# Four residual graph layers on eight cores: the second hypergraph row pipeline runs one step deeper, and the parts of the node-to-edge product are spread behind its late steps

## The chip, the cores and the metric

The kernel runs on the 8 cores of one Trainium2 chip, one graph of the batch per core. Nothing is exchanged between cores. The time is device microseconds of the slowest core. A span is the time from the first to the last instruction of one core in the profiled execution.

## The reference

For each graph, x has 1024 nodes with 256 features, and adj is 1024 x 1024 (sparse values, diagonal included). Four graph layers follow each other, each inside `x = layernorm(x + layer(x))`. The third is the one that the change touches:

```python
H = (adj != 0);  w = adj[0]                       # incidence, edge weights
Dn = 1 / (H @ w);  Be = 1 / H.sum(axis=nodes)
conv(x, W, b) = Dn * (H @ (Be * (H.T @ (x @ W.T)))) + b
h = layer_norm(relu(conv(x, W1, b1)), gamma, beta)   # 512 features
y = conv(h, W2, b2)                                  # 256 features
out = y + x
```

## The kernel before

All matrix products are made from pairs: each operand is split into a high part (a float32r cast, mostly on ScalarE, L757) and a low part (the difference, mostly on VectorE, L951), and a product is hi x hi + hi x lo + lo x hi, three matmuls per term (L457). 1024 nodes are 8 node tiles of 128. PSUM has 8 banks; `job_labels` lists the PE's jobs in the order in which they take a bank (`taken`), a job uses the bank at its place modulo 8, and `open_bank` waits until the job eight places earlier was read. `ended` is the order in which the jobs finish, by which one semaphore counts. Each engine runs its instructions in program order; the order is written out by hand on every engine.

The third layer runs in these stages. T: edge sums of the input, split as Q. Z: H times these edge sums, with features in partitions (L680), in four jobs (half of the nodes, half of the features); ScalarE casts Z to P_hi and VectorE subtracts to P_lo. Then the **row pipeline**, in steps s, over the node tiles t:

- h t (PE, six matmuls of 512 columns): the row tile times W1. VectorE scales it by the node weight and adds b1 into one of four stage slots (`rows_sum`, L1266), ScalarE applies the ReLU in place (L893), VectorE takes statistics (`rows_gather`, L1005; `moments`, L1015 and L1020), ScalarE the root (`root`, L778), VectorE the reciprocal (`invert`, L1030), POOL normalizes in place (L1435).
- hT t (PE, four transposes, L655): the normalized tile is transposed into a bank. ScalarE casts it to Q_hi (L757), VectorE subtracts to Q_lo (L951).
- y t (PE, twelve matmuls of 256 columns): hT t times W2. Two tiles share a bank; when both are done VectorE adds the row of beta W2 into ytmp (L1292), ScalarE casts that to P_hi, POOL subtracts to P_lo (L1447).
- T2 part n (PE, 16 matmuls of 256 columns): node tile n's share of the product from nodes to edges, H.T times y, over all 8 edge tiles. Part n needs y of its pair (`ylo_ready`).

In step s PE runs h s, hT (s - T_LAG) and y (s - Y_LAG), with T_LAG 3 and Y_LAG 4; there are 12 steps. Steps 0 and 1 lie inside the Z stage. h 4 to h 7 need the second half of Z, which VectorE splits after the statistics of row tile 1. After step 8 PE runs T2 part 0, after step 9 part 1, after step 10 parts 2 and 3, and behind step 11 parts 4 to 7. Then L2, the product from edges back to nodes, needs all of T2, scaled by ScalarE and VectorE.

The node weight of tile n (`node_weight`, L1217) is a sum over 1024 columns of slab times ytmp on VectorE; `weights_of_nodes(1)` (L1251 to L1253) inverts those of tiles 4 to 7 in three small instructions. Before, node weight 7 and this inversion stand ahead of the sum of row tile 2, although only row tiles 4 to 7 use them.

VectorE's order within a step is: sum of s, statistics of s - 1, split of hT, aggregate of s - 1, the y addition in every second step, reciprocal of s - 1. ScalarE's is: cast of hT, ReLU of s, root of s - 1, cast of y in every second step.

Of the kernel before, what the change touches and what calls it, by code (L numbers as in the profile page):

```python
# [31 lines left out]
NT = N // P  # L32
FC = F // P
HC = HID // P
HALF = N // 2
SLOTS = 4
# [6 lines left out]
W_L0, W_L1, W_L2A, W_L2B, W_L3 = 0, 2, 3, 5, 7  # L43
W_BETA = [W_L2B, W_L2B + 1]
W_ORDER = [W_L0, W_L0 + 1, W_L1, W_L2A, W_L2A + 1, *W_BETA, W_L3, W_L3 + 1, W_L3 + 2]
T_LAG, Y_LAG = 3, 4
STEPS = NT + Y_LAG
EARLY_H = 2
HTL_STAGES = range(HT_SLOTS * HALF // F, (HT_SLOTS + SLOTS) * HALF // F)
# [7 lines left out]
PAIRS = range(NT // 2)  # L57
# [36 lines left out]
def job_labels():  # L94

    taken, ended = [], []

    def job(*labels):
        taken.extend(labels)
        ended.extend(labels)  # L100

    job(*(("SX", t) for t in range(NT)))
    job(*(("L0", t) for t in range(NT)))
    taken += [*U_LABELS[:4], ("L1", 0), ("L1", 1)]
    ended += [*U_LABELS[:3], ("L1", 0), ("L1", 1), U_LABELS[3]]
    job(U_LABELS[4], ("beta", 0), ("L1", 2), ("L1", 3))
    job(*(("T", e) for e in range(NT)))
    taken += [("Z", h, f) for h in range(2) for f in range(FC)]
    ended += [("Z", 0, 0), ("Z", 0, 1)]
    for s in range(STEPS):  # L110
        if s == EARLY_H:
            ended += [("Z", 1, 0), ("Z", 1, 1)]
        if s < NT:
            job(("h", s))
        if 0 <= s - T_LAG < NT:
            job(("hT", s - T_LAG))
        if 0 <= s - Y_LAG < NT:
            (taken if (s - Y_LAG) % 2 == 0 else ended).append(("y", (s - Y_LAG) // 2))
        if s == NT:
            taken += [("T2", g) for g in PAIRS]  # L120
    ended += [("T2", g) for g in PAIRS]
    job(*(("L2", g) for g in PAIRS))
    job(*(("V", h, f) for h in range(2) for f in range(FC)))
    job(*(("X1", h, f) for h in range(2) for f in range(FC)))
    job(*(("A2", g) for g in PAIRS))
    job(*(("X2", h, f) for h in range(2) for f in range(FC)))

    job(*(("A3", g) for g in PAIRS))
    job(*(("L3 tile", t) for t in range(NT)))
    return taken, ended  # L130
# [57 lines left out]
def build(nc, x, xT, adj, adjT, diag, weights, rows, cols, eye, wrow, out):  # L188
    ctx = ExitStack()
    with ctx:  # L190
# [27 lines left out]
        P_hi = sb("P_hi", NT * TILE, F32R)  # L218
# [132 lines left out]
        def fmajor(t, h, f):  # L351

            return tiles_of(t, 4 * h, 4)[:, :, P * f:P * (f + 1)]
# [98 lines left out]
        def _(pe):  # L452
# [170 lines left out]
            def to_edges(kind, tiles):  # L623

                if tiles[0] == 0:
                    for g in PAIRS:
                        open_bank((kind, g))

                for n, e in [(n, e) for n in tiles if n < NT - 2 for e in range(NT)] + [(n, e) for e in range(NT) for n in tiles if n >= NT - 2]:
                    if e == 0 and n % 2 == 0:  # L630
                        pe.wait_ge(ylo_ready.sem, ylo_ready.at(n // 2))
                    label = (kind, e // 2)
                    done = n == NT - 1 and e % 2 == 1
                    product(psum(label)[:, F * (e % 2):F * (e % 2 + 1)], (slab[:, N * n + P * e:N * n + P * (e + 1)],), nm(P_hi, P_lo, n),
                            n == 0 and e % 2 == 0, n == NT - 1, (bank_done, label) if done else None)
# [33 lines left out]
            for h in range(2):  # L669
                for e in range(NT):  # L670
                    c = NT * h + e
# [15 lines left out]
            for s in range(EARLY_H, STEPS):  # L687
                rows_step(s)

                if s in (NT, NT + 1):  # L690
                    to_edges("T2", (s - NT,))
                elif s == NT + 2:
                    to_edges("T2", (2, 3))
            to_edges("T2", range(4, NT))
            for g in PAIRS:
                label = ("L2", g)
# [57 lines left out]
        def _(act):  # L754
# [5 lines left out]
            def hi_job(label, dst):  # L760
                act.wait_ge(bank_done.sem, bank_done.at(label))
                hi(label, dst, job_result(label))
# [118 lines left out]
            for f in range(FC):  # L881
                hi_job(("Z", 0, f), fmajor(P_hi, 0, f))
            for s in range(STEPS):
                if s == EARLY_H:
                    hi_job(("Z", 1, 0), fmajor(P_hi, 1, 0))
                    root(("h", (1,)))
                    hi_job(("Z", 1, 1), fmajor(P_hi, 1, 1))
                t = s - T_LAG
                if 0 <= t < NT:
                    hi_job(("hT", t), Q_hi[:, HALF * (t % SLOTS):HALF * (t % SLOTS + 1)])  # L890
                if s < NT:
                    act.wait_ge(psum_read.sem, psum_read.at(("h", s)))
                    nc.scalar.activation(slot(s % SLOTS), slot(s % SLOTS), ACT.Relu).then_inc(relu_ready.sem, relu_ready.one(("h", s)))  # L893
                if s == 0:
                    root(("h", (0,)))
                if EARLY_H <= s - 1 < NT:
                    root(("h", (s - 1,)))
                if 0 <= s - Y_LAG < NT and (s - Y_LAG) % 2:
                    g = (s - Y_LAG) // 2
                    act.wait_ge(psum_read.sem, psum_read.at(("y", g)))  # L900
                    hi(("y", g), tiles_of(P_hi, 2 * g, 2), split_tiles(ytmp[:, 2 * F * (g % 2):2 * F * (g % 2 + 1)]))
# [37 lines left out]
        def _(dve):  # L939
# [16 lines left out]
            def lo_job(label, h_, l_):  # L956
                lo(label, h_, l_, job_result(label))
# [315 lines left out]
            def rows_step(s):  # L1273

                normed = s - 1 if EARLY_H <= s - 1 < NT else None
                if s < NT:
                    rows_sum(s)
                if normed:
                    rows_gather(normed)
                if 0 <= s - T_LAG < NT:  # L1280
                    t = s - T_LAG
                    c = slice(HALF * (t % SLOTS), HALF * (t % SLOTS + 1))
                    lo_job(("hT", t), Q_hi[:, c], Q_lo[:, c])
                if normed:
                    moments(("h", (normed,)))
                if 0 <= s - Y_LAG < NT and (s - Y_LAG) % 2:
                    g = (s - Y_LAG) // 2
                    dve.wait_ge(bank_done.sem, bank_done.at(("y", g)))
                    dve.wait_ge(beta_read.sem, beta_read.at(("beta", 0)))
                    if g >= 2:  # L1290
                        dve.wait_ge(ylo_ready.sem, ylo_ready.at(g - 2))
                    nc.vector.tensor_tensor(ytmp[:, 2 * F * (g % 2):2 * F * (g % 2 + 1)].rearrange("p (t c) -> p t c", t=2), psum(("y", g))[:].rearrange("p (t c) -> p t c", t=2),  # L1292
                                            betaW[:].unsqueeze(1).to_broadcast([P, 2, F]), ALU.add).then_inc(psum_read.sem, psum_read.one(("y", g)))
                if normed:
                    invert(("h", (normed,)))
# [11 lines left out]
            invert(("h", (1,)))  # L1307
            lo_job(("Z", 1, 0), fmajor(P_hi, 1, 0), fmajor(P_lo, 1, 0))
            lo_job(("Z", 1, 1), fmajor(P_hi, 1, 1), fmajor(P_lo, 1, 1))
            node_weight(7)  # L1310
            weights_of_nodes(1)
            for s in range(EARLY_H, STEPS):
                rows_step(s)

            for h in range(2):
# [199 lines left out]
```

## Time and profile before

| what | value |
|---|---|
| time, median of 3 runs (range) | 255.61 us (255.03 to 256.25) |
| the profiled execution's own time | 253.4 us |
| its span, slowest core (all cores) | 251.6 us (249.9 to 251.6) |
| PE busy | 241.6 us, 96% of the span |
| VectorE (DVE) busy | 163.1 us, 65% |
| ScalarE (ACT) busy | 81.9 us, 33% |
| POOL busy | 28.7 us, 11% |
| chain that ended last, share on PE | 88% |

The page and all rows without another core's number are of core 4, the slowest. Starts are microseconds from the start of the span. In a timeline a row gives the start, the duration, engine and line, the operation, output<-inputs, and in brackets how long the engine was idle before and what ended that. Instructions of one engine overlap at their ends, so the next one can start before the recorded end.

### The profile page before, as it was taken

To read this page: it belongs to the slowest core of one execution; us is meant where nothing else is said; L and a number is where in the kernel's file an instruction comes from. 1 tells how busy PE (TensorE), PEld (TensorE's weight loads), DVE (VectorE), ACT (ScalarE), POOL (GpSimd) and SP (SyncE) were. 2 spreads that over 40 slices of the span, in tenths; PEclk is the share of its full clock that TensorE was granted. 3 is DMA by queue.
4 is the path that set the end of the run, shared out by engine and by line. 5 is a ranking of instruction groups with operands and counts; after the bars stand their busy time and mean duration, and the time that the engine had idled before them with its cause. 6 is when DMAs were issued, how large, how long until landed. Compare 5 with 4: busy or idle time off the path is not lost.

```text
span 251.6 us, 3930 instructions; the slowest of 8 cores (249.9 to 251.6 us)
## 1 busy us (share of the span) xinstructions
PE 241.6 (96%) x1514; PEld 217.9 (87%) x1514; DVE 163.1 (65%) x419; ACT 81.9 (33%) x172; POOL 28.7 (11%) x38
## 2 busy tenths in 40 slices
PE   8999999999999999949999999999999999999992
PEld 7689999889999988839899999978889888898892
DVE  2648998889998898897761697985045211153454
ACT  4659303346323511234531050112057122330000
POOL 0000000000000000112442200527400000000120
PEclk9999999999999999997999999999999999999998
DMA  6899999800112000000000000000000000000112
GB/s 137 306 290 314 284 330 333 274 24 3 44 39 87 0 3 0 0 0 0 3 1 3 0 0 3 0 3 0 0 0 3 0 0 1 4 0 0 44 43 83
DMA packets 9555, 16.71 MB, mean 66 GB/s; under 512 B 960, under 2 KB 4416, under 8 KB 9536
## 3 DMA queue, kind: packets, MB, share of 16 engines
q1 hardware_dynamic: 9536, 16.46, 21.0%
q8 instruction: 12, 0.20, 0.3%
q14 instruction: 7, 0.06, 0.1%
HBM read 15.41 MB, written 1.05 MB: 65 GB/s over the span
## 4 chain that ended last, share of the span: by engine, by line
PE 88%; DVE 6%; DMA 2%; ACT 2%; issue 1%; SPq 0%; DVEq 0%
PE banks L457 57%; PE banks L748 4%; PE banks L602 3%; PE banks L515 3%; PE banks L514 3%; PE banks L601 3%; PE banks L516 3%; PE banks L680 3%; PE banks L749 2%; DMA W_raw<-weights_dram 2%; PE banks L540 2%; PE banks L546 1%; PE banks L543 1%; DVE W_hi L1217 1%; PE banks L655 1%; DVE stats L1005 1%
## 5 line engine op out<-in xcount | busy, mean ns | idle before, releaser
L457 PE MATMUL banks<-A_hi,slab 128*128 128x512 f32 x128 | 40.0, 391 | 0.0
L457 PEld LDWEIGHTS banks<-A_hi,slab 128*128 128x128 f32 x128 | 24.0, 188 | 5.4 <-DVE slab L951 0.3
L457 PE MATMUL banks<-A_lo,slab 128*128 128x512 f32 x64 | 25.0, 390 | 0.0
L778 ACT ACTIVATE std<-mv,eps 128x2 f32<-128x2 f32 (+2 forms) x24 | 7.1, 296 | 52.3 <-DVE mv L1015 52.3
L951 DVE TENSOR_TENSOR slab<-ytmp,slab 128x512 fp32r<-128x512 f32 x8 | 5.5, 692 | 23.2 <-ACT slab L933 23.2
L1435 POOL TENSOR_SCALAR xres<-ytmp,negm,rstd 128x256 f32<-128x256 f32 x14 | 10.7, 772 | 85.3 <-DVE rstd L1030 85.3
L1435 POOL TENSOR_SCALAR stage<-stage,negm,rstd 128x512 f32<-128x512 f32 x8 | 6.5, 807 | 121.1 <-DVE rstd L1030 121.1
L515 PE MATMUL banks<-P_lo,A_hi 128*128 128x256 f32 x64 | 18.1, 283 | 0.0
L514 PE MATMUL banks<-P_hi,A_hi 128*128 128x258 f32 x64 | 18.0, 282 | 0.0
L516 PE MATMUL banks<-P_hi,A_lo 128*128 128x258 f32 x64 | 18.0, 282 | 0.0
L951 DVE TENSOR_TENSOR slab<-banks,slab 128x512 fp32r<-128x512 f32 x12 | 8.3, 692 | 13.7 <-ACT slab L757 13.7
L748 PE MATMUL banks<-slab,A_hi 128*128 128x512 f32 x48 | 17.0, 399 | 0.0
L601 PE MATMUL banks<-P_hi,slab 128*128 128x258 f32 x64 | 15.4, 283 | 0.0
L602 PE MATMUL banks<-P_lo,slab 128*128 128x256 f32 x64 | 15.4, 283 | 0.0
L457 PE MATMUL banks<-P_hi,slab 128*128 128x256 f32 x64 | 15.3, 281 | 0.0
L457 PE MATMUL banks<-P_lo,slab 128*128 128x256 f32 x64 | 15.3, 282 | 0.0
L457 PEld LDWEIGHTS banks<-A_lo,slab 128*128 128x128 f32 x64 | 12.0, 188 | 2.4
L457 PE MATMUL banks<-A_hi,Q_lo 128*128 128x512 f32 (+1 forms) x40 | 14.0, 350 | 0.0
L457 PE MATMUL banks<-A_hi,Q_hi 128*128 128x512 f32 (+1 forms) x40 | 14.0, 350 | 0.0
L457 PE MATMUL banks<-A_lo,Q_hi 128*128 128x512 f32 (+1 forms) x40 | 14.0, 349 | 0.0
L749 PE MATMUL banks<-slab,A_lo 128*128 128x256 f32 x48 | 13.5, 281 | 0.0
L457 PE MATMUL banks<-W_hi,P_hi 128*128 128x256 f32 (+1 forms) x32 | 11.3, 354 | 1.3 <-DVE P_lo L951 1.3
(163 smaller groups left out, 673.0 us busy)
## 6 DMA issues: line engine op xcount, KB each, us to landing
A_raw<-adjT_dram SPq DMA_DIRECT2D x16, 256.0 KB, 9.1
slab_raw<-adj_dram SPq DMA_DIRECT2D x8, 512.0 KB, 15.4
W_raw<-weights_dram SPq DMA_DIRECT2D x10, 256.0 KB, 14.9
xres<-x_dram SPq DMA_DIRECT2D x1, 1024.0 KB, 15.8
xT_raw<-xT_dram SPq DMA_DIRECT2D x3, 256.0 KB, 5.8
out_dram<-xres SPq DMA_DIRECT2D x3, 256.0 KB, 2.7
rows_sb<-rows_dram SPq DMA_DIRECT2D x1, 640.0 KB, 12.3
ytmp<-diag_dram SPq DMA_DIRECT2D x1, 512.0 KB, 10.8
```

What stands on the lines that cost most here:

```text
L457: mm = nc.tensor.matmul(o, s, v, start=(start and i == 0), stop=(stop and i == len(passes) - 1), skip_group_check=True)
L514: nc.tensor.matmul(o[:, 0:F + 2], A_hi[:, a:a + P], with_ones(m), start=m == 0, stop=False, skip_group_check=True)
L515: nc.tensor.matmul(o[:, 0:F], A_hi[:, a:a + P], tiles_of(P_lo, m), start=False, stop=False, skip_group_check=True)
L516: mm = nc.tensor.matmul(o[:, 0:F + 2], A_lo[:, a:a + P], with_ones(m), start=False, stop=last, skip_group_check=True)
L601: nc.tensor.matmul(o[:, 0:F + 2], st, with_ones(n), start=n == 0, stop=False, skip_group_check=True)
L602: mm = nc.tensor.matmul(o[:, 0:F], st, tiles_of(P_lo, n), start=False, stop=n == NT - 1, skip_group_check=True)
L680: mm = nc.tensor.matmul(psum(("Z", h, f))[:], st[k], ht_slot(c), start=(e == 0 and k == 0), stop=(e == NT - 1 and k == 1), skip_group_chec ...
L748: nc.tensor.matmul(split_tiles(psum(label)), A_hi[:, a:a + P], both_halves(m), start=m == 0, stop=False, skip_group_check=True)
L749: mm = nc.tensor.matmul(psum(label)[:, 0:F], A_lo[:, a:a + P], tiles_of(S_hi, m), start=False, stop=m == NT - 1, skip_group_check=True)
L778: nc.scalar.activation(std[:, i:i + len(norm[1])], v, ACT.Sqrt, bias=eps[:]).then_inc(std_ready.sem, std_ready.one(norm))
L951: ins = nc.vector.tensor_tensor(lo_part, src, hi_part.bitcast(F32), ALU.subtract)
L1435: ins = nc.gpsimd.tensor_scalar(d, s, negm[:, i + k:i + k + 1], rstd[:, i + k:i + k + 1], ALU.add, ALU.mult)
```

## The change

T_LAG becomes 4 and Y_LAG 5, so there are 13 steps, and hT t and y t stand one step later against h. PE runs T2 part 0 after step 8, part 1 after 9, part 2 after 10, part 3 after 11. Node weight 7 and the inversion move to the start of VectorE's step 4. In VectorE's step the split of hT moves to the front. ScalarE casts both halves of the second Z product before the ReLU of row tile 1. The bank order follows: in `taken` hT 5 takes its bank before the T2 jobs, and y 3 takes one between hT 6 and hT 7.

```diff
-T_LAG, Y_LAG = 3, 4
+T_LAG, Y_LAG = 4, 5
...
-        if 0 <= s - T_LAG < NT:
-            job(("hT", s - T_LAG))
-        if 0 <= s - Y_LAG < NT:
-            (taken if (s - Y_LAG) % 2 == 0 else ended).append(("y", (s - Y_LAG) // 2))
+        t = s - T_LAG
+        if 0 <= t < NT:
+            if t != 5:
+                taken.append(("hT", t))
+            ended.append(("hT", t))
+        if 0 <= s - Y_LAG < NT and (s - Y_LAG) % 2:
+            ended.append(("y", (s - Y_LAG) // 2))
+        elif s - Y_LAG in (0, 2, 4):
+            taken.append(("y", (s - Y_LAG) // 2))
         if s == NT:
-            taken += [("T2", g) for g in PAIRS]
+            taken += [("hT", 5), *(("T2", g) for g in PAIRS)]
+        if t == 6:
+            taken.append(("y", 3))
...
-                if s in (NT, NT + 1):
+                if NT <= s < NT + 4:
                     to_edges("T2", (s - NT,))
-                elif s == NT + 2:
-                    to_edges("T2", (2, 3))
...
-                if s == EARLY_H:
-                    hi_job(("Z", 1, 0), fmajor(P_hi, 1, 0))
-                    root(("h", (1,)))
-                    hi_job(("Z", 1, 1), fmajor(P_hi, 1, 1))
+                if s == 1:
+                    for f in range(FC):
+                        hi_job(("Z", 1, f), fmajor(P_hi, 1, f))
...
-                if s == 0:
-                    root(("h", (0,)))
+                if s < EARLY_H:
+                    root(("h", (s,)))
...
+                if 0 <= s - T_LAG < NT:
+                    t = s - T_LAG
+                    c = slice(HALF * (t % SLOTS), HALF * (t % SLOTS + 1))
+                    lo_job(("hT", t), Q_hi[:, c], Q_lo[:, c])
                 if s < NT:
                     rows_sum(s)
                 if normed:
                     rows_gather(normed)
-                if 0 <= s - T_LAG < NT:
-                    t = s - T_LAG
-                    c = slice(HALF * (t % SLOTS), HALF * (t % SLOTS + 1))
-                    lo_job(("hT", t), Q_hi[:, c], Q_lo[:, c])
...
-            node_weight(7)
-            weights_of_nodes(1)
             for s in range(EARLY_H, STEPS):
+                if s == 4:
+                    node_weight(7)
+                    weights_of_nodes(1)
                 rows_step(s)
```

PE at the first y tile, before (L655 is a set of transposes, Q_hi is a split row tile of hT, P_hi and P_lo belong to h):

```order
L655 MATMUL banks<-eye_sb,stage 128x128 x4
L457 MATMUL banks<-W_hi,P_hi 128x512
L457 MATMUL banks<-W_lo,P_hi 128x512
L457 MATMUL banks<-W_hi,P_lo 128x512
L457 MATMUL banks<-W_hi,P_hi 128x512
L457 MATMUL banks<-W_lo,P_hi 128x512
L457 MATMUL banks<-W_hi,P_lo 128x512
L655 MATMUL banks<-eye_sb,stage 128x128 x4
L457 MATMUL banks<-W_hi,Q_hi 128x256
```

PE at the same place now:

```order
L464 MATMUL banks<-W_hi,P_lo 128x512
L662 MATMUL banks<-eye_sb,stage 128x128 x4
L464 MATMUL banks<-W_hi,P_hi 128x512
L464 MATMUL banks<-W_lo,P_hi 128x512
L464 MATMUL banks<-W_hi,P_lo 128x512
L464 MATMUL banks<-W_hi,P_hi 128x512
L464 MATMUL banks<-W_lo,P_hi 128x512
L464 MATMUL banks<-W_hi,P_lo 128x512
L662 MATMUL banks<-eye_sb,stage 128x128 x4
L464 MATMUL banks<-W_hi,Q_hi 128x256
```

Between hT 0 and y 0 there now stand the six matmuls of h 5 and hT 1, where there had been h 4 and hT 1; h 4 moved ahead of hT 0.

VectorE from the split of the second half of Z (P_lo) to the first split of a transposed tile (Q_lo), before:

```order
L951 TENSOR_TENSOR P_lo<-banks,P_hi 128x4x128 [waits hi_ready] x2
L1217 SCALAR_TENSOR_TENSOR W_hi,dn<-slab,ytmp 128x1024 [waits dn_made]
L1251 TENSOR_SCALAR dinv<-dn 128x4 [waits dn_made]
L1252 RECIPROCAL dinv<-dinv 128x4 [waits dve_step]
L1253 SCALAR_TENSOR_TENSOR dn<-dn,dinv 128x4 [waits dve_step]
L1266 SCALAR_TENSOR_TENSOR stage<-banks,dn,rows_sb 128x512 [waits bank_done,dve_step]
L1266 SCALAR_TENSOR_TENSOR stage<-banks,dn,rows_sb 128x512 [waits bank_done]
L1005 BN_STATS stats<-stage 128x6 [waits relu_ready]
L951 TENSOR_TENSOR Q_lo<-banks,Q_hi 128x512 [waits hi_ready]
```

and now:

```order
L955 TENSOR_TENSOR P_lo<-banks,P_hi 128x4x128 [waits hi_ready] x2
L1270 SCALAR_TENSOR_TENSOR stage<-banks,dn,rows_sb 128x512 [waits bank_done] x2
L1009 BN_STATS stats<-stage 128x6 [waits relu_ready]
L1019 BN_AGGR mv<-stats 128x2 [waits dve_step]
L1024 TENSOR_SCALAR negm<-mv 128x1 [waits var_ready]
L1034 RECIPROCAL rstd<-std 128x1 [waits std_ready]
L1221 SCALAR_TENSOR_TENSOR W_hi,dn<-slab,ytmp 128x1024 [waits dn_made]
L1255 TENSOR_SCALAR dinv<-dn 128x4 [waits dn_made]
L1256 RECIPROCAL dinv<-dinv 128x4 [waits dve_step]
L1257 SCALAR_TENSOR_TENSOR dn<-dn,dinv 128x4 [waits dve_step]
L955 TENSOR_TENSOR Q_lo<-banks,Q_hi 128x512 [waits hi_ready,dve_step]
```

The node weight and its inversion passed the two sums, and the aggregate, sign and reciprocal of row tile 2 now also stand ahead of the first Q_lo.

VectorE in the later steps with a y addition (L1292 before, L1296 now), before:

```order
L1266 SCALAR_TENSOR_TENSOR stage<-banks,dn,rows_sb 128x512 [waits bank_done]
L1005 BN_STATS stats<-stage 128x6 [waits relu_ready]
L951 TENSOR_TENSOR Q_lo<-banks,Q_hi 128x512 [waits hi_ready]
L1015 BN_AGGR mv<-stats 128x2 [waits dve_step]
L1020 TENSOR_SCALAR negm<-mv 128x1 [waits var_ready]
L1292 TENSOR_TENSOR ytmp<-banks,betaW 128x512 [waits beta_read,bank_done]
L1030 RECIPROCAL rstd<-std 128x1 [waits std_ready]
```

and now:

```order
L955 TENSOR_TENSOR Q_lo<-banks,Q_hi 128x512 [waits hi_ready]
L1270 SCALAR_TENSOR_TENSOR stage<-banks,dn,rows_sb 128x512 [waits bank_done]
L1009 BN_STATS stats<-stage 128x6 [waits relu_ready]
L1019 BN_AGGR mv<-stats 128x2 [waits dve_step]
L1024 TENSOR_SCALAR negm<-mv 128x1 [waits var_ready]
L1296 TENSOR_TENSOR ytmp<-banks,betaW 128x512 [waits beta_read,bank_done]
L1034 RECIPROCAL rstd<-std 128x1 [waits std_ready]
```

The split moved from behind the statistics to ahead of the sum.

## Rows read from the trace of the kernel before

**Rows 1.** Span and mean granted clock of single cores

```profile
core 4: 251.6 us, clock 0.989
...
core 6: 251.2 us, clock 0.991
```

**Rows 2.** Waits of PE: line <- releaser: us in total, times, longest

```profile
PE banks L457 <- DVE Q_lo L951: 2.4, 1, 2.4
PE banks L457 <- DVE P_lo L951: 1.3, 1, 1.3
```

**Rows 3.** Timeline of PE: y0, h5, hT2, then h6, hT3, y2, h7, y3

```profile
113.27 0.55 PE L457 MATMUL banks<-W_hi,Q_hi 128*128 128x256 f32 x1 [2.40 <-DVE Q_lo L951]
...
115.97 0.54 PE L457 MATMUL banks<-W_hi,P_hi 128*128 128x512 f32 x1
...
117.50 0.60 PE L655 MATMUL banks<-eye_sb,stage 128*128 128x128 f32 x4
...
119.36 0.40 PE L457 MATMUL banks<-W_hi,P_hi 128*128 128x512 f32 x1
...
120.76 0.60 PE L655 MATMUL banks<-eye_sb,stage 128*128 128x128 f32 x4
121.11 0.37 PE L457 MATMUL banks<-W_hi,Q_hi 128*128 128x256 f32 x1
...
122.62 0.40 PE L457 MATMUL banks<-W_hi,P_hi 128*128 128x512 f32 x1
...
124.38 0.36 PE L457 MATMUL banks<-W_hi,Q_hi 128*128 128x256 f32 x1
```

**Rows 4.** Windows behind the 2.4 us wait on cores 2, 4, 5, 6; PEclk is the granted clock

```profile
113.30:116.00 2.70, 2.70 (x14) 2.60 (x14) 2.31 (x7) 1.25 (x3) 0.78 (x2) 0.50 0.00 0
...
113.30:116.00 2.70, 2.70 (x13) 2.70 (x14) 2.41 (x7) 1.63 (x4) 0.77 (x1) 0.50 0.00 0
...
113.30:116.00 2.70, 2.70 (x15) 2.51 (x14) 2.43 (x7) 1.42 (x4) 0.77 (x1) 0.61 0.00 0
...
114.30:117.30 3.00, 3.00 (x19) 2.68 (x20) 2.58 (x8) 1.70 (x4) 0.77 (x1) 1.00 0.00 0
```

**Rows 5.** Timeline of DVE in the row pipeline

```profile
105.96 0.69 DVE L1005 BATCH_NORM_STATS2 stats<-stage 128x6 f32<-128x512 f32 x1 [0.70 <-ACT stage L893]
106.75 0.18 DVE L1015 BATCH_NORM_AGGREGATE mv<-stats 128x2 f32<-128x6 f32 x1
...
107.38 1.27 DVE L951 TENSOR_TENSOR P_lo<-banks,P_hi 128x512 fp32r<-128x512 f32 x2
108.56 1.22 DVE L1217 SCALAR_TENSOR_TENSOR W_hi<-slab,ytmp 128x1024 fp32r<-128x1024 f32 x1
...
110.44 1.41 DVE L1266 SCALAR_TENSOR_TENSOR stage<-banks,dn,rows_sb 128x512 f32<-128x512 f32 x2
111.88 0.69 DVE L1005 BATCH_NORM_STATS2 stats<-stage 128x6 f32<-128x512 f32 x1
112.49 0.67 DVE L951 TENSOR_TENSOR Q_lo<-banks,Q_hi 128x512 fp32r<-128x512 f32 x1
...
119.56 0.18 DVE L1015 BATCH_NORM_AGGREGATE mv<-stats 128x2 f32<-128x6 f32 x1
...
119.85 0.69 DVE L1292 TENSOR_TENSOR ytmp<-banks,betaW 128x512 f32<-128x512 f32 x1
```

**Rows 6.** Timeline of ACT: root of row tile 1, cast behind it, first cast of y

```profile
106.97 0.29 ACT L778 ACTIVATE std<-mv,eps 128x1 f32<-128x1 f32 x1 [0.57 <-DVE mv L1015]
107.17 0.56 ACT L757 CAST P_hi<-banks 128x512 fp32r<-128x512 f32 x1
...
120.57 0.62 ACT L757 CAST P_hi<-ytmp 128x512 fp32r<-128x512 f32 x1 [0.51 <-DVE ytmp L1292]
```

**Rows 7.** Node weight 6 on DVE (core 4), normalization of row tile 0 on POOL (core 5)

```profile
102.96 1.62 DVE L1217 SCALAR_TENSOR_TENSOR W_hi<-slab,ytmp 128x1024 fp32r<-128x1024 f32 x1
...
102.59 2.21 POOL L1435 TENSOR_SCALAR stage<-stage,negm,rstd 128x512 f32<-128x512 f32 x1 [102.14 <-DVE rstd L1030]
```

## The prediction

> **What bounds the kernel now.** I read the cores first [rows 1]: core 4 is the slowest and sets the time, core 6 lies 0.4 below it. PE is by far the busiest engine of the page, so the second view was the list of PE's waits [rows 2]: after the first 10 us there are only two, 1.3 us for the DVE split of the Z product (P_lo) and 2.4 us for the split of the first transposed row tile (Q_lo). Both lie in the row pipeline. The timeline of PE there, at the row pipeline, [rows 3] shows the third loss: y0, twelve matmuls, starts at 113.27 and lasts until 115.97, 2.70 us, while y2, the same work, takes 1.51 us (121.11 to 122.62); and h5 takes 1.53 instead of 1.40 us. That is 1.19 + 0.13 = 1.32 us. The windows [rows 4] give the cause: on core 4 the granted clock was 0.50 there, the 1.2 GHz level, right after PE's 2.4 us of idleness, while on core 6, whose PE idles as long, it stayed at 1.00. Cores 2 and 5 fell like core 4; the other five kept their clock. So what can be won is 1.3 + 2.4 us of waits on every core and 1.3 us of clock on some. Everything behind y0 is PE work without a wait down to the end, so a shift of y3 is a shift of the span.
>
> **The change, part by part.** No instruction is added or removed on any engine; they only change places.
>
> (1) PE meets h4 ahead of hT0. It reaches h4's wait 0.35 us earlier (a set of transposes lasts 120.76 to 121.11 [rows 3]), but the release doesn't move: on DVE, sum, statistics and reciprocal of row tile 1 and then the two Z splits stand in the old order and end at 107.38 + 1.27 = 108.65 [rows 5]. ScalarE now casts Z before the ReLU of row tile 1, but both casts end before that ReLU is due. This wait grows by 0.35 us; no gain.
>
> (2) Node weight 7 and the three small instructions behind it move from before sum(2) to after the reciprocal of row tile 2. They take 110.44 - 108.56 = 1.88 us [rows 5]. Row tiles 2 and 3 are summed 1.88 us earlier, but nobody waits for that: the 1.88 us now stand in front of the split of hT0.
>
> (3) When does y0 start? DVE is free for the next instruction at 108.57 (0.08 before the end of the split). Then: the two sums until the statistics, 111.88 - 110.44 = 1.44; statistics to the end of the reciprocal, 107.38 - 105.96 = 1.42; the node weight block, 1.88; the split, 0.67; to PE, 113.27 - 113.16 = 0.11 [rows 3, 5]. Together 5.52, so y0 starts at 114.09, 0.82 later than before. PE has done h5 by then (1.40), and it arrives at 108.76 + 2 x (1.40 + 0.35) = 112.26, so it waits 1.8 us from its last issue. Where before had y0 and h5 behind it at 117.50, the change has them at 115.60. So far it leads by 1.9 us on core 4, by 0.6 on a core that kept its clock.
>
> (4) Now the split of hT stands first in DVE's step, ahead of sum and statistics, where it had stood behind them. Before, ScalarE's cast of hT ran beside DVE's sum and statistics. Now the step is one closed chain over two engines: split, sum, statistics, aggregate (DVE), root (ACT), cast of the next hT (ACT), next split. From [rows 5, 6]: 0.59 split, 0.67 sum, 0.79 statistics to aggregate (105.96 to 106.75), 0.22 to the root, 0.20 until ScalarE takes the next instruction (106.97 to 107.17), 0.61 cast and hand-over: 3.08 us. PE's step is 1.40 + 0.35 + 1.51 = 3.26, so y1 and y2 come in time. But every second step also has the y addition on DVE (0.69) and its cast on ScalarE (0.62), and in step 6 both stand ahead of the cast of hT3: 0.59 + 0.67 + 0.79 + 0.29 + 0.72 + 0.52 + 0.61 = 4.19. The split of hT3 thus comes 3.08 + 3.08 + 4.19 = 10.35 us after that of hT0, and y3 starts at 114.09 + 10.35 = 124.44. PE wants it at 114.09 + 2 x 3.26 + 1.51 + 0.35 = 122.47, since there is no h8 in step 8 to fill: **a new wait of about 2.0 us**.
>
> (5) Before, y3 started at 124.38 on core 4 [rows 3], with exactly the same PE work behind it (all h, hT0 to hT4, y0 to y2). So on core 4 the lead is gone: +0.06. On a core that kept its clock y3 started 1.32 earlier against its DVE, and the change costs 124.44 - (124.38 - 1.32) = 1.4 us.
>
> (6) The spread node-tile parts. Each is 16 matmuls with 256 columns, as y's twelve are (1.51 us, 0.12 each), so 1.9 to 2.0 us of PE wherever it stands. Steps 8 to 11 then hold 0.35 + 1.51 + 1.9 = 3.8 us of PE each, and DVE's steps, with no sum left in them, are shorter than that; the waits that the parts could have filled didn't exist before (no PE wait behind y0), so I cost this at nothing. Its cover is the part itself; without it steps 9 to 11 would each wait. Bounds: 0 and, if one more split is late, 0.5 us. The new bank order moves no release past its user: the tightest is the sum of h7, which follows the split of hT3 and ends at about 125.0, for the T2 banks that PE opens behind y3 at 124.44 + 1.51 = 125.95. The tail (y7, parts 4 to 7, the masks and the split of T2 on DVE) keeps its mutual order.
>
> (7) POOL. Node weight 7 now meets POOL's normalization of row tile 2. The trace shows this pair once per core, at node weight 6 [rows 7]: on core 4 DVE's instruction takes 1.62 us where node weight 7 took 1.22 [rows 5], on core 5 POOL's is the long one with 2.21 us. In the change DVE's starts first, so I take 0 for DVE, with an upper bound of 0.4; hT2, which reads that POOL result, comes 4 us later. The Trainium skill ("SBUF — State Buffer", section "Who interferes with whom") says that a DVE instruction with two SBUF inputs and a GpSimd instruction that reads SBUF exclude each other and that issue order decides who blocks. By that rule the sum is the same, since DVE issues first; were POOL first, it would be 0.4 longer, as on core 4.
>
> **The sum.** Core 4: 251.6 + 0.1. Core 6, which kept its clock: 251.2 + 1.4 = 252.6, the new slowest, against a slowest of 251.6: +1.0 in this execution. Had the clock fallen on core 6 in the run before (three chances in eight), before would be 252.5 and the difference 0.1. Weighted: 5/8 x 1.0 + 3/8 x 0.1 = 0.66. The profiled execution took 253.4 us, 1.8 more than its span, and lies 2.2 below the median 255.61; I put the difference on the median: **256.2 us**.
>
> **Rivals.**
> - *The pipeline closes up (faster).* If ScalarE's cast of hT3 got ahead of the y cast in effect, or DVE's odd step were no longer than PE's, y3 would wait only for PE. Then y3 starts at 122.5, 1.9 earlier on core 4 and 0.6 on core 6: slowest 251.2 - 0.6 = 250.6, -1.0, 254.6. For: y0 and h5 do end earlier. Against: ScalarE takes its instructions in order, and y's cast stands ahead. Chance 0.12, half of it beyond 0.5%.
> - *The clock falls at a new wait (slower).* The waits before h4, y0 and y3 are all near 1.8 to 2.0 us from the last issue, each with transposes (hT1, hT4) or none ahead. Three of eight cores fell after 2.4 us of idleness as the trace counts it, none at the 1.3 us before h4. If a core falls at y3, nothing behind it absorbs the 1.3 us (a fall at y0 would be eaten by y3's wait). It decides as soon as the slowest core, or one within 1 us of it, falls: 252.6 + 1.3 = 253.9, +2.3, 257.9. For: eight cores have the chance. Against: each single wait is shorter than the one that made it fall. Chance 0.24.
> - *It does nothing.* The new waits are as long as the old and the clock loss stays, 255.6. Chance 0.06.
> - The forecast, the serial chain with a wait at y3 and a full clock: 0.58.
>
> **From these the numbers.** 0.5%, about what a measurement of this kernel can tell from no change, is 1.3 us. Faster: half of the first rival, 0.06. Slower: the second rival and the end of the forecast where POOL's 0.4 and a late split come on top, 0.28. Within: 0.66. The range leaves out half of the faster rival and the last of the slower: 255.0 to 257.8.
>
> **What the changed profile would show.** PE's waits: three in the row pipeline instead of two (h4 for P_lo, y0 and y3 for Q_lo), the last near 124 us with ScalarE's cast of hT3 right behind its y cast. The clock at 1.00 from 107 to 124. y1 and y2 without a wait, the end of the T2 parts where it was on core 4. Wrong if y3 follows hT4 at once; if PE waits at y4 or later; if a core shows 0.50 behind y3; if the node weight takes over 1.3 us.

## The result and the profile after

| what | before | changed |
|---|---|---|
| median of 20 runs each, same chip | 255.16 us | 255.83 us |
| ratio of the two, 95% interval | | 1.0032 (1.0016 to 1.0048) |
| profiled execution, its slowest span | 253.4, 251.6 us | 255.45, 253.6 us |
| span of the other cores | 249.9 to 251.5 us | 251.6 to 253.4 us |

The ratio leaves out one run before, of 281.98 us, that fell in a second, slower state of the chip; it stands for +0.8 us (0.4 to 1.2), which is no change by the 0.5% bound. The interval lies above 1, so the change costs a little. The page after is of core 6, the slowest. First the cores of the changed kernel:

```profile
core 0: 252.3 us, clock 0.997
core 1: 253.4 us, clock 0.987
core 2: 251.6 us, clock 0.997
core 3: 253.1 us, clock 0.992
core 4: 252.1 us, clock 0.997
core 5: 252.4 us, clock 1.000
core 6: 253.6 us, clock 0.992
core 7: 252.2 us, clock 0.992
```

Cores 1, 3, 6 and 7 lie lower than the rest. The mean over the span doesn't say where a clock fell: before, core 6 had 0.991 [rows 1], as low as a core that fell in the row pipeline, and kept its clock there [rows 4]. So the windows of the row pipeline decide. PE's waits in the row pipeline, in the list of waits of core 5, which kept its clock (line <- releaser: us in total, times, longest):

```profile
PE banks L464 <- issue: 1.8, 1, 1.8
PE banks L464 <- DVE Q_lo L955: 1.7, 1, 1.7
PE banks L464 <- DVE P_lo L955: 1.7, 1, 1.7
```

There are three, where [rows 2] had two. The timeline of PE on core 5 places them at h4, y0 and y3, and shows the last transposes (hT4) ahead of y3 and the first matmul of L2:

```profile
109.12 0.47 PE L464 MATMUL banks<-W_hi,P_hi 128*128 128x512 f32 x1 [1.70 <-DVE P_lo L955]
...
114.86 0.36 PE L464 MATMUL banks<-W_hi,Q_hi 128*128 128x256 f32 x1 [1.84 <-issue]
...
122.86 0.60 PE L662 MATMUL banks<-eye_sb,stage 128*128 128x128 f32 x4
...
125.16 0.39 PE L464 MATMUL banks<-W_hi,Q_hi 128*128 128x256 f32 x1 [1.70 <-DVE Q_lo L955]
...
148.94 0.28 PE L464 MATMUL banks<-Q_hi,ht 128*128 128x256 f32 x1
```

The profile calls the wait at y0 "issue", which is its word where it finds no releaser. The split of hT0 ends at 114.07 + 0.69 = 114.76 (below) and y0 starts 0.10 later, as it did at 0.11 before, so the split releases it. Core 6 at the same two places, y0 and y3:

```profile
115.87 0.36 PE L464 MATMUL banks<-W_hi,Q_hi 128*128 128x256 f32 x1 [1.83 <-issue]
...
126.51 0.39 PE L464 MATMUL banks<-W_hi,Q_hi 128*128 128x256 f32 x1 [0.50 <-DVE Q_lo L955]
```

and its windows behind them (length, then PE, PEld, DVE, ACT and POOL busy with counts, the granted clock, DMA):

```profile
115.80:118.80 3.00, 2.93 (x14) 2.87 (x15) 2.38 (x7) 1.40 (x3) 0.77 (x1) 0.61 0.00 0
126.50:130.00 3.50, 3.49 (x29) 3.49 (x30) 2.88 (x7) 1.40 (x3) 1.11 (x2) 1.00 0.00 0
```

Behind y0 core 6's granted clock is 0.61 over the window (a part at 2.4 GHz, the rest at 1.2), and its wait at y3 is 0.50 us instead of 1.70. Cores 1, 3 and 7 look the same. So four of eight cores lost their clock at y0, three before. Behind y3 it is 1.00 on all eight.

DVE on core 5, from the node weight on:

```profile
111.76 1.21 DVE L1221 SCALAR_TENSOR_TENSOR W_hi<-slab,ytmp 128x1024 fp32r<-128x1024 f32 x1
...
113.00 0.62 DVE L1255 TENSOR_SCALAR dinv<-dn 128x4 f32<-128x4 f32 x1
...
114.07 0.69 DVE L955 TENSOR_TENSOR Q_lo<-banks,Q_hi 128x512 fp32r<-128x512 f32 x1
...
117.14 0.69 DVE L955 TENSOR_TENSOR Q_lo<-banks,Q_hi 128x512 fp32r<-128x512 f32 x1 [0.31 <-ACT Q_hi L762]
...
120.20 0.69 DVE L955 TENSOR_TENSOR Q_lo<-banks,Q_hi 128x512 fp32r<-128x512 f32 x1 [0.30 <-ACT Q_hi L762]
...
122.55 0.69 DVE L1296 TENSOR_TENSOR ytmp<-banks,betaW 128x512 f32<-128x512 f32 x1
...
124.42 0.69 DVE L955 TENSOR_TENSOR Q_lo<-banks,Q_hi 128x512 fp32r<-128x512 f32 x1 [1.10 <-ACT Q_hi L762]
```

Each later split waits for ScalarE's cast: 3.07 and 3.06 us from one split to the next, then 4.22. ScalarE in the long step, root of row tile 5, cast of y, cast of hT3:

```profile
122.47 0.29 ACT L783 ACTIVATE std<-mv,eps 128x1 f32<-128x1 f32 x1 [0.25 <-DVE mv L1019]
123.28 0.62 ACT L762 CAST P_hi<-ytmp 128x512 fp32r<-128x512 f32 x1 [0.51 <-DVE ytmp L1296]
123.80 0.58 ACT L762 CAST Q_hi<-banks 128x512 fp32r<-128x512 f32 x1
```

ScalarE idles 0.51 us for DVE's y addition, casts y, and only then hT3, for which PE's y3 waits. POOL's normalization of row tile 2 on core 5:

```profile
112.01 1.59 POOL L1440 TENSOR_SCALAR stage<-stage,negm,rstd 128x512 f32<-128x512 f32 x1 [3.28 <-DVE rstd L1034]
```

**A yardstick.** When the row pipeline is entered differs by up to 1.7 us between the cores of one execution, in the changed kernel (107.06 to 108.72) as in the one before (106.94 to 108.40). So I measure from the start of the split of Z (the DVE row with x2 [rows 5]; 107.71 on core 5 after) to where PE starts y0, y3 and L2. For core 5 after that is 114.86 - 107.71 = 7.15, 17.45 and 41.23. For core 6 before, which kept its clock, L2 follows the split of Z by 147.83 - 108.40 = 39.43:

```profile
108.40 1.27 DVE L951 TENSOR_TENSOR P_lo<-banks,P_hi 128x512 fp32r<-128x512 f32 x2
...
147.83 0.28 PE L457 MATMUL banks<-Q_hi,ht 128*128 128x256 f32 x1
```

Under "kept" and "fell" stand the cores whose clock did not, or did, fall in the row pipeline.

| kernel | y0 | y3, kept | L2, kept | L2, fell | cores that fell |
|---|---|---|---|---|---|
| before | 5.89 | 15.7 | 39.43 | 40.7 to 40.95 | 3 |
| changed | 7.15 | 17.44 | 41.22 | 41.55 | 4 |

(15.7 was read on the five cores that kept it; the prediction's 124.38 - 1.32 less 107.38 gives the same.) A core that keeps its clock in both loses 1.8 us, one that falls in both 0.6 to 0.8. The +0.8 of the ratio lies between, near the second: the slowest core is probably mostly one that fell. In 16 of the 20 executions of the changed kernel its mean clock was 0.993 or less; where it fell only the profiled execution shows.

The two profiled executions lie further apart, 253.6 - 251.6 = 2.0 us. Of this 1.3 us is the entry: the slowest core reached the split of Z at 108.72 now and at 107.38 before, less than the 1.7 us by which single cores of one execution differ. The rest is the change: L2 at 41.55 against core 4's 40.72, 0.8 us.

### The profile page after: what moved, and what is told of

Read it like the earlier page. It is cut to its first block, busy times and chain, and to the rows that moved or that the text cites. A ratio compares the mean times of both kernels' runs of the same rounds, so it can differ in the third digit from the quotient of the medians.

```text
span 253.6 us, 3930 instructions; the slowest of 8 cores (251.6 to 253.6 us)
## 1 busy us (share of the span) xinstructions
PE 243.0 (96%) x1514; PEld 218.9 (86%) x1514; DVE 164.4 (65%) x419; ACT 82.4 (32%) x172; POOL 29.4 (12%) x38
## 4 chain that ended last, share of the span: by engine, by line
PE 87%; DVE 6%; ACT 2%; issue 2%; DMA 2%; SPq 0%; DVEq 0%
PE banks L464 55%; PE banks L753 4%; PE banks L609 3%; PE banks L522 3%; PE banks L608 3%; PE banks L521 3%; PE banks L523 3%; PE banks L687 3%; PE banks L754 2%; PE banks L547 2%; DMA W_raw<-weights_dram 2%; PE banks L550 2%; PE banks L553 2%; DVE W_hi L1221 1%; PE banks L662 1%
## 5 line engine op out<-in xcount | busy, mean ns | idle before, releaser
L1440 POOL TENSOR_SCALAR stage<-stage,negm,rstd 128x512 f32<-128x512 f32 x8 | 7.3, 910 | 123.6 <-DVE rstd L1034 123.6
```

What stands on the lines that cost most here:

```text
L1440: ins = nc.gpsimd.tensor_scalar(d, s, negm[:, i + k:i + k + 1], rstd[:, i + k:i + k + 1], ALU.add, ALU.mult)
```

## The experiments

Four questions: does ScalarE's y cast make the wait at y3; what are the other parts of the change worth; what does the clock do; and what would a row pipeline without these waits give. The longer lag alone, without the other parts, was not run. Ratios are against the kernel before in runs on the same chip. Kernels were run in three groups, with a median before of 254.29, 255.18 and 254.99 us.

**The y cast out of the cycle (first group).** In the changed kernel ScalarE casts y one step later, behind the next cast of hT; the order by which the casts are counted follows.

```diff
                     hi_job(("hT", t), Q_hi[:, HALF * (t % SLOTS):HALF * (t % SLOTS + 1)])
+                y_hi(s - 1)
                 if s < NT:
...
-                if 0 <= s - Y_LAG < NT and (s - Y_LAG) % 2:
-                    g = (s - Y_LAG) // 2
-                    act.wait_ge(psum_read.sem, psum_read.at(("y", g)))
-                    hi(("y", g), tiles_of(P_hi, 2 * g, 2), split_tiles(ytmp[:, 2 * F * (g % 2):2 * F * (g % 2 + 1)]))
+            y_hi(STEPS - 1)
```

> The changed kernel, but ScalarE casts y of a pair behind the next step's cast of hT, no longer ahead of it. My theory (the closed chain over VectorE and ScalarE makes y3 late, and the y cast ahead of hT3's cast is the part that PE cannot cover): the split of hT3 comes about 1.1 us earlier, PE's wait at y3 falls from 1.7 to about 0.6 us in the record on cores that kept the clock, and the time falls by 0.8 to 1.0 us against the changed kernel, to within 0.2 us of the kernel before. Rival (the wait at y3 comes from the deeper lag and the bank order, not from the cast): no change against the changed kernel, 0.8 us over before.

254.54 us, ratio 1.0013 (0.9992 to 1.0033). The timeline of PE on core 1 at y0 and y3:

```profile
113.67 0.36 PE L464 MATMUL banks<-W_hi,Q_hi 128*128 128x256 f32 x1 [1.84 <-issue]
...
122.83 0.38 PE L464 MATMUL banks<-W_hi,Q_hi 128*128 128x256 f32 x1 [0.57 <-DVE Q_lo L959]
```

From y0 to y3 it is 9.16 us instead of 10.30, the wait is 0.57, and L2 starts at 40.27 where the clock held, 0.95 earlier than in the changed kernel. So the wait at y3 is made by the y cast ahead of the cast of hT3: 1.1 us of it. The rest is the closed chain of three even steps. By the ratios the time fell only by 1.0032 - 1.0013, 0.5 us, less than expected, and the intervals overlap; three cores fell at y0, with L2 at 40.8.

**The split back behind the statistics (first group).** In the changed kernel VectorE's step is again sum, statistics, split.

```diff
-                    lo_job(("hT", t), Q_hi[:, c], Q_lo[:, c])
                 if s < NT:
                     rows_sum(s)
                 if normed:
                     rows_gather(normed)
...
+                    lo_job(("hT", t), Q_hi[:, c], Q_lo[:, c])
```

> The changed kernel, but VectorE's step in the old order: sum, statistics, split of hT. My theory: the split of hT0 now waits for the sum of row tile 4 and the statistics of 3 as well (1.3 us more), so y0 starts 1.3 us later and PE waits there for over 3 us from its last issue; the later steps are shorter, so the wait at y3 almost goes (0.5 us). On a core that keeps its clock the time is 0.1 us under the changed kernel; a core whose clock falls at y0 has nothing behind to absorb it and is 1.0 us over it. I expect most cores to fall: 1.2 to 1.6 us over the kernel before. Rival (the old order was better because ScalarE's cast ran beside it): 1 us under the changed kernel.

256.4 us, ratio 1.0075 (1.0044 to 1.0105). y0 waits 3.09 us, to 8.41 behind the split of Z; y3 waits 0.24. Where the clock held L2 starts at 40.99, but five cores fell, with L2 at 42.3 to 42.6, and by the ratio the time is 1.9 us over before, more than expected. The windows behind y0, a core that fell (core 1) and one that didn't (core 0):

```profile
115.00:119.00 4.00, 3.56 (x15) 3.45 (x16) 3.02 (x10) 1.69 (x4) 1.17 (x2) 0.57 0.00 0
...
115.00:119.00 4.00, 3.45 (x24) 3.18 (x25) 3.12 (x10) 1.70 (x4) 1.05 (x2) 1.00 0.00 0
```

In the same 4 us one executed 15 matmuls, the other 24. Without y3's wait nothing absorbs the fall. So the split at the front takes 3.09 - 1.84 = 1.25 us from y0's wait and gives 1.70 - 0.24 = 1.46 us back at y3.

**Node weight back (second group).** In the changed kernel node weight 7 and the inversion stand ahead of the sum of row tile 2, as before.

```diff
+            node_weight(7)
+            weights_of_nodes(1)
             for s in range(EARLY_H, STEPS):
-                if s == 4:
-                    node_weight(7)
-                    weights_of_nodes(1)
```

> The changed kernel with node weight 7 and the inversion back ahead of the sum of row tile 2. My theory (the block stands in front of the split of hT0 in both places, so its move bought nothing; in the changed place it also cost 0.46 us, because the small dinv instruction waited for POOL's normalization of row tile 2): y0 starts at most 0.1 us away from where the changed kernel starts it, counted from the Z split, the dinv instruction takes 0.16 us again, and the time is within 0.2 us of the changed kernel, 0.8 us over before. Rival (the move itself delayed y0 by 1.9 us): 1.5 us or more under the changed kernel.

256.18 us, ratio 1.0032 (1.0007 to 1.0057), the changed kernel's own ratio; L2 at 41.19 and 41.54 (three cores fell). y0 stands at 7.11. The instruction behind the node weight takes 0.17 us again, but the split of hT0 now waits for its cast, since the root of row tile 2 comes later. The timeline of DVE on core 3:

```profile
110.19 0.17 DVE L1255 TENSOR_SCALAR dinv<-dn 128x4 f32<-128x4 f32 x1
...
114.08 0.69 DVE L955 TENSOR_TENSOR Q_lo<-banks,Q_hi 128x512 fp32r<-128x512 f32 x1 [0.31 <-ACT Q_hi L762]
```

Ahead of the sums or behind them, the block leaves this split at the same time, to 0.04 us; ahead of them it is ScalarE's cast that comes last.

**Node weight behind the split (second group).** In the changed kernel the block stands behind the split of hT0 in step 4.

```diff
                     lo_job(("hT", t), Q_hi[:, c], Q_lo[:, c])
+                if s == 4:
+                    node_weight(7)
+                    weights_of_nodes(1)
...
             for s in range(EARLY_H, STEPS):
-                if s == 4:
-                    node_weight(7)
-                    weights_of_nodes(1)
```

> The changed kernel with node weight 7 and the inversion behind the split of hT0, still in step 4 and ahead of the sum of row tile 4. My theory (a closed chain over VectorE and ScalarE sets y3, so a block taken from y0's way comes back at the next step): the wait at y0 goes (1.8 to under 0.3 us in the record), one of about 1.3 us appears at y1, y3 still waits about 1.8 us, and the time stays within 0.3 us of the changed kernel. Rival (the wait at y0 is what costs, for itself and for the clock): 1.5 us under the changed kernel.

257.19 us, ratio 1.0082 (1.0051 to 1.0113): slower than expected by about 1 us. There is no wait at y0 and one at y1; y3 at 17.43, and L2 at 41.2 on three cores, stand where they do in the changed kernel. On the other five L2 starts at 42.7. The timeline of PE on core 0 at y1 and y3:

```profile
119.71 0.39 PE L464 MATMUL banks<-W_hi,Q_hi 128*128 128x256 f32 x1 [1.43 <-DVE Q_lo L955]
...
126.99 0.39 PE L464 MATMUL banks<-W_hi,Q_hi 128*128 128x256 f32 x1 [1.90 <-DVE Q_lo L955]
```

and the windows behind y3 on cores 0 and 3:

```profile
128.00:131.00 3.00, 3.00 (x16) 3.00 (x16) 2.25 (x8) 1.10 (x4) 0.77 (x1) 0.50 0.00 0
...
128.00:131.00 3.00, 3.00 (x28) 3.00 (x27) 2.37 (x7) 0.97 (x3) 0.77 (x1) 1.00 0.00 0
```

This is my slower rival, in another kernel: the clock falls behind y3, where nothing absorbs it, and five cores lose 1.5 us. Both waits of core 3 were as long (1.41 and 1.91) and it kept its clock, so the length of the waits does not decide it alone.

**The node-tile parts as before (first group).** In the changed kernel PE runs parts 2 and 3 both behind step 10.

```diff
-                if NT <= s < NT + 4:
+                if s in (NT, NT + 1):
                     to_edges("T2", (s - NT,))
+                elif s == NT + 2:
+                    to_edges("T2", (2, 3))
```

> The changed kernel, but parts 2 and 3 of T2 both behind step 10, as before. My theory: placing the parts hides no wait, so 0 to 0.2 us more than the changed kernel (a small wait at y7 at most). Rival (the spread parts cover late splits and are what holds the loss down): over 0.5 us more than the changed kernel, with waits at y7 or in steps 9 to 12.

255.49 us, ratio 1.0047 (1.0024 to 1.0070). L2 starts at 41.44 and 41.74, 0.2 us later than in the changed kernel (one core at 41.83). y7 now follows y6 at once, and its first matmul issues 0.26 us behind the one before it, where two matmuls of y lie 0.12 apart: a short wait that the list of waits doesn't count. It is 0.14 of the 0.2 us that the spread is worth; the ratio alone doesn't show them.

**The Z casts alone (third group).** In the kernel before ScalarE casts both halves of the second Z product ahead of the ReLU of row tile 1, as in the change.

```diff
-                if s == EARLY_H:
-                    hi_job(("Z", 1, 0), fmajor(P_hi, 1, 0))
-                    root(("h", (1,)))
-                    hi_job(("Z", 1, 1), fmajor(P_hi, 1, 1))
+                if s == 1:
+                    for f in range(FC):
+                        hi_job(("Z", 1, f), fmajor(P_hi, 1, f))
```

> The kernel before with one part of the change: ScalarE casts both halves of the second Z product ahead of the ReLU of row tile 1. My theory: VectorE splits them behind the reciprocal of row tile 1 in both orders, so h4, y0 and the time stay as before within 0.1 us. Rival (the cast released the split late): h4 up to 0.5 us earlier, 0.5 us under before.

255.08 us, ratio 0.9989 (0.9964 to 1.0014); h4 at 1.41 and y0 at 5.89, as before. It does nothing.

**Node weight alone, lags 3 and 4 (first group).** The kernel before with only the move of node weight 7 and its inversion to step 4.

```diff
-            node_weight(7)
-            weights_of_nodes(1)
             for s in range(EARLY_H, STEPS):
+                if s == 4:
+                    node_weight(7)
+                    weights_of_nodes(1)
```

> The kernel before with one part of the change: node weight 7 and the inversion of the weights at the start of VectorE's step 4; the lags of 3 and 4 stay. My theory: here the split of hT0 stands in step 3, ahead of the moved block, so the 1.88 us really leave the way to y0. y0 starts 1.9 us earlier, PE's wait there falls from 2.4 to about 0.6 us in the record, a new one of about 0.7 us stands at y1, the clock does not fall. y3 comes 0.8 us earlier on a core that kept its clock before and 1.9 us on one that fell: 1.0 to 1.5 us under the kernel before. Rival (node weight 7 costs VectorE the same wherever it stands, so moving it gives nothing): the time of the kernel before within 0.2 us.

252.43 us, ratio 0.9909 (0.9882 to 0.9936): 1.9 us less than before by the medians, 2.3 by the ratio. The timeline of PE on core 6 at y0 and y1:

```profile
111.27 0.36 PE L457 MATMUL banks<-W_hi,Q_hi 128*128 128x256 f32 x1 [0.53 <-DVE Q_lo L951]
...
116.02 0.39 PE L457 MATMUL banks<-W_hi,Q_hi 128*128 128x256 f32 x1 [1.24 <-DVE Q_lo L951]
```

Here the first split still stands ahead of the block, so y0 comes 1.88 us earlier (4.01 instead of 5.89). The block delays y1 instead, by more than expected: 1.24 us of wait, 0.45 of it because the small instruction behind the node weight takes 0.62 us as in the changed kernel. Yet the time fell more than expected: no core's clock fell in the row pipeline, and L2 starts at 38.98 to 39.13 on all (39.05 on core 6). That is 0.4 less than on the cores of before that kept it and 1.8 less than on those that fell. The same move gives about 2 us at the short lag and nothing at the long one.

**The gaps of VectorE filled, short lag (second group).** On top of the last kernel, the splits of the two beta weights stand between sum and statistics of row tiles 0 and 1, where VectorE had idled for the ReLU (the 0.70 of [rows 5]), and the Z casts are early. A second kernel also puts node weight 7 between the aggregate and the reciprocal of row tile 2, beside ScalarE's root.

```diff
             rows_sum(0)
+            split_weight(W_BETA[0])
             rows_gather(0)
...
             rows_sum(1)
+            split_weight(W_BETA[1])
             rows_gather(1)
```

> The kernel before, lags of 3 and 4, with node weight 7 at step 4, and in addition VectorE's two idle stretches behind the sums of row tiles 0 and 1 (0.70 us each, waiting for the ReLU) filled with the weight splits that stood elsewhere; ScalarE casts both Z halves behind the ReLU of row tile 1, ahead of its root. My theory (VectorE's order sets h4, y0 and y1): all of VectorE's chain comes 1.4 us earlier, the wait at h4 almost goes, and the time is 1.3 to 1.6 us under that of the kernel with the node weight alone moved, so about 3.5 us under before. Rival (ScalarE or PE is next): no more than 0.5 us under it.

252.11 us, ratio 0.9883 (0.9840 to 0.9926). The split of Z starts 1.1 us earlier (mean over the cores 106.45, before 107.6), L2 at 39.05 behind it as in the kernel it builds on, and the mean span is 248.9 against 250.0 of the kernel it builds on. The ratio moved by 0.0026, 0.7 us, half of what was expected, and the intervals overlap.

```diff
+                if s == 3:
+                    node_weight(7)
+                    weights_of_nodes(1)
                 if normed:
                     invert(("h", (normed,)))
```

> As the kernel with the gaps filled, but node weight 7 and the inversion stand in step 3, between the aggregate and the reciprocal of row tile 2, where POOL has nothing to normalize. My theory (POOL's normalization holds up the dinv instruction by about 0.5 us, and the root of ScalarE is covered by the block): dinv takes 0.16 us, the wait at y1 shrinks by 0.7 us, the time is 0.3 to 0.7 us under that of the gaps alone. Rival (POOL's result then comes 1.9 us later and hT2 waits for it): the same time or more, with a wait at hT2 of over 0.5 us.

251.8 us, ratio 0.9871 (0.9833 to 0.9909). POOL's normalization now starts behind the block; the small instruction takes 0.17 us, y1 waits 0.25, and L2 stands at 38.33, 0.7 better than the last. The ratios differ by only 0.0012, and the intervals overlap.

**Both lags with what helped them (third group).** The long lag with the late y cast and the filled gaps, its node weight at the start of step 4 as in the changed kernel, beside the last kernel again.

> The changed kernel's lags of 4 and 5 with everything that helped elsewhere: y cast behind the cast of hT, the two idle stretches of VectorE filled, the Z casts behind the ReLU of row tile 1. My theory (in the deep pipeline the split of hT0 comes behind the statistics of row tile 2 and the node weight, and no placement heals that): the Z split and all behind it come 1.1 to 1.4 us earlier than in the changed kernel, the waits at y0 and y3 stay at 1.8 and 0.5 us, 0.8 to 1.5 us under before, but 1.5 us over the short lag with the same fillings. Rival (VectorE's load, not the lag, was the loss): as fast as the short lag.

253.09 us, ratio 0.9931 (0.9904 to 0.9958); waits of 1.77 us at y0 and 0.57 at y3, none at h4, L2 at 40.27 on every core. The timeline of PE on core 1 at y0 and y3:

```profile
113.85 0.36 PE L464 MATMUL banks<-W_hi,Q_hi 128*128 128x256 f32 x1 [1.77 <-issue]
...
123.00 0.39 PE L464 MATMUL banks<-W_hi,Q_hi 128*128 128x256 f32 x1 [0.55 <-DVE Q_lo L959]
```

No core's clock fell, though the wait at y0 is as long as in the changed kernel. What is missing is the wait at h4 ahead of it; that this is why, one execution doesn't show.

> The kernel with the gaps filled and the node weight between aggregate and reciprocal of row tile 2, lags 3 and 4, on the same chip as the deep lag's best case: 3.0 to 3.5 us under before (ratio 0.987), no recorded wait over 0.3 us in the row pipeline, the clock at full rate there on all cores.

250.96 us, ratio 0.9854 (0.9818 to 0.9889), with L2 at 38.35 on every core. By the ratio it is 3.7 us (1.5%) under the kernel before, faster than both the kernel before and the changed one. In the row pipeline PE's list of waits has one line left, and the window from 105 to 125 us on core 2 shows PE busy for 19.60 of 20 us at full clock, VectorE for 18.49:

```profile
PE banks L457 <- DVE Q_lo L951: 0.3, 1, 0.3
```

```profile
105.00:125.00 20.00, 19.60 (x119) 16.59 (x119) 18.49 (x48) 9.88 (x21) 6.36 (x7) 1.00 0.00 1
```

Between the two lie 40.27 - 38.35 = 1.9 us. Not all of it is the lag: the node weight stands beside the root only in the short one, and that place gave 0.7 us above; at the long lag it was not tried. Against the short lag with its node weight also at the start of step 4 (the first kernel with the gaps filled) it is 40.27 - 39.05 = 1.2 us. VectorE, nearly full, did not give PE its operands a step ahead in any kernel run here.

## Why the prediction came out as it did

The direction held, and the size came close: +0.6 us forecast, +0.8 measured. The mechanism named, a closed chain that makes y3 wait, was right; one term and the clock were not, and that the number is this near is in part luck. Step by step:

- **(1), h4's wait grows, its release doesn't move: right.** h4 starts 1.41 us behind the split of Z in both kernels; the early Z casts alone did nothing.
- **(2), the block moves in front of the first split of hT: right; its length was not, see (3).** Put back ahead of the sums it changed y0 by 0.04 us.
- **(3), y0 at 5.52 us behind VectorE's free time, 6.71 behind the start of the split of Z: too early by 0.44.** It stands at 7.15. From the node weight's start to the split's it took 114.07 - 111.76 = 2.31 us, not 1.88; the reason is in (7).
- **(4), the closed chain: right, to 0.05 us.** Steps of 3.07, 3.06 and 4.22 us against 3.08, 3.08 and 4.19; y0 to y3 in 10.30 against 10.35. The y cast made 1.1 of the 1.7 us of wait at y3, as the late cast showed. The profile counts that wait as 1.70 us from the recorded end of the transposes (123.46); from their last issue, 122.86 + 0.35, it is 1.95, against about 2.0.
- **(5), core 4 +0.06, a core that kept its clock +1.4: too low by 0.4 and more:** +1.8 where the clock held, through (3), and 0.6 to 0.8 where it fell in both, through (3) and the fall that the sum didn't have.
- **(6), the spread parts at nothing, bound 0.5: the size is 0.2 us** in favour of the spread.
- **(7), POOL at 0 for VectorE, bound 0.4: this is the step that failed.** The node weight kept its 1.21 us, as I said. I did not look at the instruction behind it. POOL's normalization starts at 112.01 beside the node weight and takes 1.59 us instead of 0.77. DVE's small TENSOR_SCALAR starts at 113.00, takes 0.62 instead of 0.17, and ends at 113.62, with POOL at 112.01 + 1.59 = 113.60. So on all eight cores, and in every kernel here in which the two met; where they didn't meet (node weight back, behind the split, or beside the root) it took 0.17. The Trainium skill ("SBUF — State Buffer", section "Who interferes with whom") has the mechanism: the shared port pair is an exclusive lock, held for a whole instruction by whoever issues first, and TENSOR_SCALAR can be in a mode that needs it. By that rule the node weight blocks POOL, and POOL, waiting since 112.01, then blocks the next instruction of DVE; the trace agrees with the times of both rows, but doesn't show the mode of the small instruction. I had asked only who blocks whom in the first meeting. The trace before already held the case: on core 4 the normalization started at 102.43, beside the two splits of a beta weight, and it was the instruction behind them, the node weight at 102.96, that took 1.62 us [rows 7].

```profile
102.17 0.87 DVE L1065 SCALAR_TENSOR_TENSOR W_lo<-W_raw,cols_sb,W_hi 128x256 fp32r<-128x256 f32 x2
102.43 1.08 POOL L1435 TENSOR_SCALAR stage<-stage,negm,rstd 128x512 f32<-128x512 f32 x1 [101.99 <-DVE rstd L1030]
```

- **The clock at 1.00 from 107 to 124: wrong.** Four cores fell at y0, behind waits of 1.7 or 1.3 at h4 and 1.8 us at y0, though the one wait of 2.4 us was gone. That this would cost little, as I wrote in the second rival, did come true: the fall shortens y3's wait from 1.7 to 0.5 and costs 41.55 - 41.22 = 0.33 us. The rival itself (a fall behind y3) didn't happen in this execution on any core, but did on five cores of a close relative.

How near the number came is in part luck. With the 0.4 us that (3) missed, the prediction's own sum gives 0.66 + 0.4 = 1.1 us, against 0.8 measured (0.4 to 1.2). And for the profiled execution it forecast +1.0, where +2.0 was measured, most of it from the entry of the slowest core. Why one core's clock falls and another's, with the same waits, doesn't, stays open.

## What to carry to other kernels

A deeper software pipeline can help only where the engine that releases the steps has room: here VectorE and ScalarE, each in order, formed a closed chain, and the extra step only put more of their work in front of what PE waits for. Before choosing a lag, write the chain of one step over all engines, odd steps with their extra work too, and compare it with PE's step; then try the moves of the change one by one, since one of them alone gave about 2 us at the old lag. Where a long VectorE instruction meets a POOL one, price the instruction behind it as well.

## What was unexpected of the hardware

- A 4-element-wide TENSOR_SCALAR on DVE took 0.62 us instead of 0.17, ending within 0.02 us of a POOL instruction that the DVE instruction before it had held up by 0.82 us.
- The clock fell to the 1.2 GHz level on four of eight cores of the changed kernel after two idle stretches of 1.3 to 1.8 us, and on five after 1.43 and 1.90 us in the node weight experiment. After 0.53 and 1.24 us (and 0.8 or 1.3 at h4) no core fell, nor did one after 1.77 and 0.57 us without a wait at h4 (the long lag with the gaps filled). Each is one execution.
- A fall can be nearly free: 0.33 us where a wait for VectorE follows it, 1.3 to 1.6 us where none does.
